# Two batches of the third normalisation moved into the last units, with a new order of evictions, row copies and table decoding around stage two

### What does this kernel compute?

```python
x = x + ga * _L0_attn_ref(h, ...)                  # 16 heads, ALiBi
h = _layernorm(x, axis=-1) * (1 + cb) + sb
x = x + gb * _L0_ffn_ref(h, ...)
h = _layernorm(x, axis=-1) * (1 + ca) + sa         # layer 1: the third normalisation
x = x + ga * _L1_attn_ref(h, ...)                  # starts with the q, k, v projections
...
def _L0_ffn_ref(x, ...):
    amp = sigmoid(x @ amp_w + amp_b)
    ph = tanh(x @ ph_w + ph_b) * math.pi
    h = (cos(ph) + sin(ph)) * amp
    for l in range(2):
        e = h @ ent_w[l] + ent_b[l]
        h = _layer_norm(h + e @ ent_pw[l] + ent_pb[l], ln3_g[l], ln3_b[l])
        t = einsum('bsd,pdf->pbsf', h, path_w[l]) + path_b[l]
        h = _layer_norm(h + sum(t * (cos(phase[l]) + sin(phase[l]))), ln4_g[l], ln4_b[l])
    return h
...
# layer 1's feed-forward: weights are lut[idx], decoded to dense matrices by the kernel
```

### Which lines change?

- The third normalisation runs its first two batches one by one. VectorE takes batch 0's statistics before those of unit 14 and batch 1's before those of unit 15, with batch 0's modulation right behind; it took both before unit 15's, and both modulations after the last `gated`. Batch 0 is transposed into banks 0 and 1, batch 1 into banks 2 and 3 (before, both into banks 2 and 3). GpSimd and ScalarE take the batches one by one too, and PE transposes batch 0 as soon as its x is written.
- `z` of the last batch puts its amplitude half into banks 6 and 7 and its phase half into 2 and 3; the amplitude half no longer waits for batch 2's evictions, the phase half does.
- ScalarE's `bias_row` is split: the copies of rows 0 and 1 stand before batch 2's sigmoids, the rest between batch 2's sigmoids and tanhs. VectorE takes `row_mean(0)` and `row_mean(1)` before `weight_lo(0)` and `wrap(1)`. Rows 2 and 3 go through bank 7.
- `decode_last(1)` leaves the step after the last head; the same four operations (`decode_late(v, 1)`) stand on VectorE just before the low halves of the first projections.

```diff
@@ LayerNorm: statistics, modulate, inverse, split_lo, scalar and tensor alike
-        def modulate(self, v, b0):
-            for sl in range(2):
+        def modulate(self, v, b0, slots=(0, 1)):
+            for sl in slots:
                 b = 2 * b0 + sl
                 for c in range(KT):
                     v.wait_ge(self.turned, 2 * KT + KT * b + c + 1)
                     v.wait_ge(self.lo, KT * b + c + 1)
-                    v.tensor_scalar(self.tq[sl][:, c, :], self.banks[2 * b0 + c][:, :],
+                    v.tensor_scalar(self.tq[sl][:, c, :], self.banks[KT * b + c][:, :],
...
-    ln2 = LayerNorm("ln2", xq3, tq3, bank[2:4] + bank[6:8], 1, CA, SA)
+    ln2 = LayerNorm("ln2", xq3, tq3, bank[0:4] + 2 * bank[6:8], 1, CA, SA)
...
     def z_bank(b, j):
-        return bank[(0, 1, 2, 3)[j] if b < LASTB else (2, 3, 6, 7)[j]]
+        return bank[(0, 1, 2, 3)[j] if b < LASTB else (6, 7, 2, 3)[j]]
+
+    def row_out(i):
+        return bank[4 if i < 2 else 7][0:1, i % 2 * D:(i % 2 + 1) * D]
@@ GpSimd, in the loop over units
+                if u >= NU - 2:
+                    early = u - (NU - 2)
+                    ln2.inverse(g, 0, (early,))
+                    g.wait_ge(ln2.rstd, early + 1)
+                    part = slice(early * TB, (early + 1) * TB)
+                    g.tensor_tensor(mean[:, part], mean[:, part], rstd[:, part], ALU.mult).then_inc(s_nmr2, 1)
                 g.wait_ge(s_ve, u + 1)
                 g.tensor_tensor(rstd[:, tiles], vareps[:, tiles], mhalf[:, tiles], ALU.pow).then_inc(s_rs, 1)
...
-                if u == NU - 2:
-                    ln2.inverse(g, 0)
-                    for b_ in range(2):
...
@@ ScalarE
-            bias_row(0, 1)
-            z_act(2)
+            bias_copy(0, 1)
+            z_act(2, (0,))
+            bias_hi(0, 1)
+            z_act(2, (1,))
             z_act(3)
...
-            ln2.scalar(act, 0)
+                ln2.scalar(act, 0, (b,))
@@ VectorE
                 if n == NSTEP:
                     decode_last(0)
-                    decode_last(1)
...
+            row_mean(0)
+            row_mean(1)
             weight_lo(0)
             wrap(1)
-            row_mean(0)
-            row_mean(1)
             row_lo(0)
             row_lo(1)
...
+                if u == NU - 2:
+                    ln2.free_slots(v)
+                if u >= NU - 2:
+                    v.wait_ge(s_xb2, u - (NU - 2) + 1)
+                    ln2.statistics(v, 0, mean, (u - (NU - 2),))
                 if u == NU - 1:
-                    v.wait_ge(s_xb2, 2)
-                    ln2.free_slots(v)
-                    ln2.statistics(v, 0, mean)
+                    ln2.modulate(v, 0, (0,))
                 statistics(u)
...
             gated(NU - 1)
-            ln2.modulate(v, 0)
+            ln2.modulate(v, 0, (1,))
...
+            decode_late(v, 1)
             projections(0)
@@ PE
                         elif b == LASTB:
-                            pe.wait_ge(s_act2, 4 * LASTB if w == 0 else 4 * (LASTB - 1))
+                            pe.wait_ge(s_act2, 4 * LASTB if w == 1 else 4 * (LASTB - 1))
...
                 if u == 1:
+                    pe.wait_ge(s_act2, 4 * B)
                     stage_row(2)
                     stage_row(3)
...
-                    if b == 1:
-                        pe.wait_ge(s_act2, 4 * B)
                     if b == 2:
+                        pe.wait_ge(s_rf, 2)
+                    if b == 3:
                         pe.wait_ge(s_rf, 4)
...
+            pe.wait_ge(s_xm, TB)
+            ln2.tensor(pe, 0, (0,))
             pe.wait_ge(s_xm, TB * 2)
-            ln2.tensor(pe, 0)
+            ln2.tensor(pe, 0, (1,))
...
+                if isinstance(b, int) and b == 0:
+                    pe.wait_ge(s_xm, TB * 3)
...
             pe.wait_ge(s_wlo3, WPIECES)
-            pe.wait_ge(s_xm, TB * B)
             projections(0)
             projections(1)
+            pe.wait_ge(s_xm, TB * B)
             ln2.tensor(pe, 1)
```

More of the change, by code:

```diff
@@ L256, in __init__ @@
         def __init__(self, tag, xq, tq, banks, layer, scale, shift):
-            self.xq, self.tq, self.banks = xq, tq, banks if len(banks) == 4 else 2 * list(banks)
+            self.xq, self.tq, self.banks = xq, tq, banks if len(banks) == 2 * B else B * list(banks)
             self.layer, self.scale, self.shift = layer, scale, shift
@@ L272, in vector, with statistics @@
             self.modulate(v, b0)
-        def statistics(self, v, b0, negative=None):
-            for sl in range(2):
+        def statistics(self, v, b0, negative=None, slots=(0, 1)):
+            for sl in slots:
                 b = 2 * b0 + sl
@@ L305, in gpsimd, with inverse @@
             self.split_lo(g, b0)
-        def inverse(self, g, b0):
-            for sl in range(2):
+        def inverse(self, g, b0, slots=(0, 1)):
+            for sl in slots:
                 b = 2 * b0 + sl
@@ L312, in inverse, with split_lo @@
                                 ALU.pow).then_inc(self.rstd, 1)
-        def split_lo(self, g, b0):
-            for sl in range(2):
+        def split_lo(self, g, b0, slots=(0, 1)):
+            for sl in slots:
                 b = 2 * b0 + sl
@@ L320, in split_lo, with scalar @@
                                     hT_hi[:, c, ds(b * S, S)], ALU.subtract).then_inc(self.lo, 1)
-        def scalar(self, act, b0):
-            for sl in range(2):
+        def scalar(self, act, b0, slots=(0, 1)):
+            for sl in slots:
                 b = 2 * b0 + sl
@@ L327, in scalar, with tensor @@
                     act.activation(hT_hi[:, c, ds(b * S, S)], self.tq[sl][:, c, :], ACT.Copy).then_inc(self.hi, 1)
-        def tensor(self, pe, b0):
-            for sl in range(2):
+        def tensor(self, pe, b0, slots=(0, 1)):
+            for sl in slots:
                 b = 2 * b0 + sl
@@ L336, in tensor @@
                             pe.wait_ge(self.xn, b * TB + t + 1)
-                        ins = pe.transpose(self.banks[2 * b0 + c][:, t * P:(t + 1) * P],
+                        ins = pe.transpose(self.banks[KT * b + c][:, t * P:(t + 1) * P],
                                            self.xq[sl][:, t, c * P:(c + 1) * P], ident[:, :])
@@ L1091, in _ @@
                                     ).then_inc(s_wlo3, 1)
-                if u == NU - 2:
-                    ln2.inverse(g, 0)
-                    for b_ in range(2):
-                        g.wait_ge(ln2.rstd, b_ + 1)
-                        part = slice(b_ * TB, (b_ + 1) * TB)
-                        g.tensor_tensor(mean[:, part], mean[:, part], rstd[:, part], ALU.mult).then_inc(s_nmr2, 1)
             ln2.split_lo(g, 0)
@@ L1229, in weight_hi, with bias_copy, bias_hi @@
                     act.activation(wst_hi[:, i, c, :], wst[i][:, c, :], ACT.Copy, scale=gain).then_inc(s_whi2, 1)
-            def bias_row(*two):
+            def bias_copy(*two):
                 act.wait_ge(s_rmm, two[-1] + 1)
                 for i in two:
-                    ps = w_bank(i)[0:1, i % 2 * D:(i % 2 + 1) * D]
                     if i > 1:
                         act.wait_ge(s_rlo, i - 1)
-                    act.activation(wrows[i % 2][:], ps, ACT.Copy, accum_out=rsum[:, i:i + 1]).then_inc(s_rf, 1)
+                    act.activation(wrows[i % 2][:], row_out(i), ACT.Copy, accum_out=rsum[:, i:i + 1]
+                                   ).then_inc(s_rf, 1)
+            def bias_hi(*two):
                 for i in two:
@@ L1293, in _ @@
                 if u == 0:
-                    bias_row(2, 3)
+                    bias_copy(2, 3)
+                    bias_hi(2, 3)
                 if WFIRST <= u < WFIRST + WPIECES:
@@ L1910, in stage_row @@
                 l = i // 2
-                out = w_bank(i)[0:1, i % 2 * D:(i % 2 + 1) * D]
+                out = row_out(i)
                 pe.wait_ge(s_wc, weight_done(i))
```

### What does the profiler show before the change?

The page is one execution under the profiler, slowest core; times in us unless marked ns, Lnnn a source line. Parts: engine busy times, 40 slices in busy tenths (PEclk is TensorE's granted clock), DMA queues, the critical chain, the costliest instruction groups (busy, mean ns, idle before and its releaser), DMA issues. The chain is left out here.

```text
span 957.6 us, 16709 instructions
## 1 busy us (share of the span) xinstructions
PE 882.5 (92%) x5373; PEld 516.0 (54%) x5373; DVE 759.9 (79%) x1813; ACT 599.5 (63%) x1410; POOL 668.1 (70%) x831
## 2 busy tenths in 40 slices
PE   6998999999999999999999998779995998879998
PEld 4654556655555655565555565425563554434555
DVE  6868998898899888988888997876888758873232
ACT  5788878868777877788677786355442455424321
POOL 2668898999899998999898897673563522355231
PEclk9999999999999999999999999889997899999999
DMA  9555555543344344444444445400781003400001
GB/s 339 174 114 141 127 115 134 116 78 72 72 84 78 69 76 82 78 70 76 78 71 74 83 77 150 138 1 1 156 147 34 1 1 88 88 23 1 23 22 44
DMA packets 223402, 81.33 MB, mean 85 GB/s; under 512 B 215717, under 2 KB 215897, under 8 KB 222425
## 3 DMA queue, kind: packets, MB, share of 16 engines
q1 hardware_dynamic: 223320, 80.33, 38.2%
HBM read 25.74 MB, written 2.12 MB: 29 GB/s over the span
## 5 line engine op out<-in xcount | busy, mean ns | idle before, releaser
L979 POOL TENSOR_TENSOR parts<-prob,parts 128x512 f16<-128x512 f32 (+3 forms) x256 | 247.1, 984 | 13.2 <-ACT parts L1165 3.1
L973 POOL TENSOR_SCALAR prob<-prob,sinv 128x512 f32<-128x512 f32 (+3 forms) x256 | 154.6, 604 | 64.6 <-DVE sinv L1505 44.3
L1174 ACT ACTIVATE prob<-prob,smin 128x512 f32<-128x512 f32 (+3 forms) x256 | 140.5, 550 | 49.4 <-DVE smin L1486 49.2
L1165 ACT ACTIVATE parts<-prob 128x512 f16<-128x512 f32 (+3 forms) x256 | 119.9, 468 | 59.3 <-POOL prob L973 49.7
L1486 DVE CUSTOM_DVE_ANT_0 prob<-bank,alibi 128x512 f32<-128x512 f32 (+3 forms) x256 | 110.9, 485 | 16.2 <-PE bank L99 10.7
L1888 PE MATMUL bank<-turned,v_hi 128*128 128x128 f16 (+3 forms) x512 | 102.6, 300 | 8.6 <-DMA turned<-parts 8.2
L99 PE MATMUL bank<-hT_hi,wqk_hi 128*128 128x512 f16 x256 | 97.8, 382 | 0.4 <-DVE hT_lo L538 0.3
L99 PE MATMUL bank<-hT_lo,wqk_hi 128*128 128x512 f16 x256 | 97.8, 382 | 0.0
L99 PE MATMUL bank<-hT_hi,wqk_lo 128*128 128x512 f16 x256 | 97.7, 382 | 0.0
L1442 DVE TENSOR_SCALAR onehot<-idx,entry,lutb 128x1072 f16<-128x1072 f16 x116 | 85.4, 777 | 0.0
L1401 DVE SCALAR_TENSOR_TENSOR q_lo<-bank,bcol,q_hi 128x512 f16<-128x512 f32 x64 | 47.9, 748 | 42.5 <-ACT q_hi L1127 42.2
(11 more groups left out here) (304 smaller groups left out, 2378.8 us busy)
## 6 DMA issues: line engine op xcount, KB each, us to landing
turned<-parts SPq DMA_TRANSPOSE x272, 2.9
stage<-in_wqk SPq DMA_DIRECT2D x8, 512.0 KB, 4.2
idx<-in_idx SPq DMA_DIRECT2D x1, 2144.0 KB, 14.4
stage<-in_wv SPq DMA_DIRECT2D x4, 512.0 KB, 5.9
stage<-in_wo SPq DMA_DIRECT2D x4, 512.0 KB, 4.0
gate<-gate_rows SPq DMA_DIRECT2D x4, 512.0 KB, 4.3
entpw<-in_entpw SPq DMA_DIRECT2D x2, 1024.0 KB, 5.5
entwT<-in_entwT SPq DMA_DIRECT2D x2, 1024.0 KB, 7.6
```

Source lines behind the costliest of these rows:

```text
L973: g.tensor_scalar(part, part, sinv[:, t:t + 1], PS, ALU.mult, ALU.mult).then_inc(s_norm, 1)
L979: g.tensor_tensor(prob_part(1, t), prob[:, SOFF[t]:SOFF[t] + (t + 1) * P], prob_part(0, t), ALU.subtract).then_inc(s_plo0, 1)
L1165: act.activation(prob_part(0, t), prob[:, SOFF[t]:SOFF[t] + (t + 1) * P], ACT.Copy).then_inc(s_phi0, 1)
L1174: act.activation(part, part, ACT.Exp, bias=smin[:, t:t + 1], scale=-1.0, accum_out=ssum[:, t:t + 1]).then_inc(s_exp, 1)
```

### How fast was the old version?

| what | before |
| --- | --- |
| time, median of 3 runs | 958.02 us (956.91 to 958.79) |
| time of the profiled execution | 959.38 us |
| its span | 957.6 us |
| PE busy | 882.5 us (92%) |
| VectorE (DVE) busy | 759.9 us (79%) |
| GpSimd (POOL) busy | 668.1 us (70%) |
| ScalarE (ACT) busy | 599.5 us (63%) |
| PE busy, 640 to 650 us | 7.72 us, granted clock 0.61 |
| PE busy, 720 to 730 us | 6.49 us, granted clock 0.98 |
| PE busy, 730 to 740 us | 4.65 us, granted clock 0.50 |
| PE busy, 740 to 750 us | 9.00 us, granted clock 0.66 |

### What was predicted before the run?

The prediction took VectorE's list to set the sine chain behind z and the tail's end, with PE full behind the decode. It summed 8.3 + 2 + 0.4 - 1 = 9.7 us, giving 948.3 us, range 944.5 to 952.5 us.

### Did it help?

New time over old: 0.9848, so faster.

| | before | after |
| --- | --- | --- |
| time, median of the runs of this comparison | 957.46 us (955.91 to 958.79, 4 runs) | 945.07 us (942.78 to 948.71, 4 runs) |
| ratio, 95% interval | | 0.9848 (0.9816 to 0.9881) |
| time of the profiled execution | 959.38 us | 948.71 us |
| its span | 957.6 us | 946.9 us |

The change makes the kernel faster by 1.5%, which is 14.6 us of 958.02 and puts it at 943.5 us (940.4 to 946.6). The two medians of the table stand 12.4 us apart, a ratio of 0.9871, which is a smaller gain but inside that interval.

What follows compares the result with a forecast made beforehand.

Steps and rivals of the forecast that it cites:

- a net 1 us: Decode move as a whole: 2 us gained at the last head less 1 us lost where it lands.
- The change around the last batch's z: Front: PE's 6.96 us wait and 2.6 us of half clock vanish; VectorE's list starts the units 8.3 us sooner.
- 2.6 us of half clock: Last batch's z: its first twelve matmuls, about 0.43 us apart instead of 0.215, speed up if PE stays busy.
- The decode at its old place: Behind the last head: 5.8 us of VectorE work leaves, but PE is full just behind, so 2 us gained.
- The decode at its new place: Before the first projections' low halves: VectorE has 6.4 us idle, the third normalisation's second half waits, 1 us lost.
- The tail: Gated products to last modulation: VectorE alone sets the end, only its 0.49 us gap goes, 0.4 us gained.

### Why was the prediction right in its direction and too small?

The kernel got faster as forecast, for the three places that the prediction named, but 943.5 us by the first comparison's ratio is 1 us under the range of 944.5 to 952.5 us. The miss is narrow: the median of those four runs, 945.1 us, and the second comparison's 946.9 us (of the same two kernels, measured once more) are inside. The mechanism that was missed is at the last attention head, and its size is far outside what was reckoned.

**The main cause.** Three stalls of PE were taken away, and no part alone is the whole. Moving the decode of table weights away from the last attention head, with nothing else changed, took 7.0 us off the way from there to ScalarE's first sigmoid. Reordering ScalarE's and VectorE's lists around the last batch's z took away PE's 7 us wait, and alone brought the first gated product of the last units 8.1 us nearer to the last head. Taking the third normalisation's first two batches one by one takes 2.4 us off the way from there to the first projection. In time the parts are worth 4.3 us (2.5 to 6.2), 5.0 us (2.6 to 7.3) and 4.3 us (1.8 to 6.8) alone, and 14.6 us (11.4 to 17.6) together, 11.1 us (6.1 to 16.1) when measured once more. The forecast had the second about right; the first, at a net 1 us, and the third, at 0.4 us, are what made it too small.

**The change around the last batch's z, sized at 8.3 us: right in the trace.** The prediction took PE's 6.96 us wait for the tanhs, held up by a row mean queued on VectorE, and 2.6 us of half clock, and let VectorE's list set the gain at 8.3 us. Alone, this part brought the first unit 8.3 us nearer and left 8.0 us in the trace at the end. That it came out so exactly is in part luck: PE then waited 1.84 us for GpSimd's half of the sines and not for VectorE's, and 0.5 us of the lead were there before this part begins. By time it was 5.0 us (2.6 to 7.3). The two profiled executions overstate it: this kernel's was 2.1 us under the median of its seven runs, the other's 1.4 us over the median of the kernel before.

**The decode at its old place, sized at 2 us: this is the step that failed.** It said that PE was full behind the decode, so that little would move. PE was full behind z, but not at the last head: VectorE's decode kept the head's low half waiting 4.5 us, PE was idle for 4.99 us, and then ran the head's output products at half clock, 0.42 us each where the undisturbed kernel has 0.27. With the decode moved and nothing else changed, the first sigmoid came 7.0 us nearer to the head and the kernel took 953.7 us in place of 958.7. The sum had 2 us where 7.0 were (5.8 to 7.0, by which of the four kernels that keep the decode there is compared). In time it is 4.3 us (2.5 to 6.2) alone. The rows that would have shown it are PE's own between 600 and 620 us, where only VectorE's groups had been read: the wait for `ctx_lo`, 5.0 us in one piece, is PE's second longest between 560 and 670 us. A group of VectorE with no idle time ahead of it was read by its own length, with little behind it to delay; it costs what waits behind it, and the clock too.

The granted clock shows the part that the clock had in it: 0.58 between 612 and 618 us before, 1.00 after, behind a gap of 4.99 us and of 0.48 us. Of the 7.0 us, 4.5 are the shorter wait, and 2.5 the faster way from PE's first matmul to the sigmoid (5.3 us before, 2.8 after). The Trainium skill, "TensorE: Matmul & The Clock Gate", section "What's actually happening", has the half rate (1.2 of 2.4 GHz) as the state in which activity is missing, and activity as what lifts it; the two windows agree.

**The decode at its new place, sized at 1 us: it costs 2.0 us.** It takes 8.3 us in the tail, where 5.8 us were reckoned from its old place, against 6.4 us of idle time that VectorE had there. With the decode alone put back in the changed kernel, it was 1.3 us ahead of the changed one behind the projections, though it had come 0.8 us later to the first gated product, and the two make 2.0 us (1.27 + 0.76). From the first projection to the last low half of the values, the kernel with the decode moved alone took 1.4 us more than the one before. Either number may hold some of the clock: with the tail alone changed the clock stayed full in that stretch, and it took 2.2 us less than with the decode put back, neither having a decode there.

**The tail, sized at 0.4 us: it gives 2.4 us.** The prediction had VectorE's last modulation set the start of the projections, as PE started 0.4 us behind it. The bracket on PE's row named another: GpSimd's low half of batch 0, 1.24 us. That half needed batch 0's modulation alone, which stood behind the last gated products. In the changed kernel it is done at 731.5 us, while the last modulation runs until 732.8 us, and PE starts at 731.60. That PE would stay cold for the projections came true: 0.63 us a matmul until 735.8 us, where it later takes 0.38. Two instructions that end close together were taken for cause and effect.

**What was not foreseen at all: the row products of stage two run at half clock.** These are the f32 products between the feed-forward's first two units. In the changed kernel PE reaches the first unit before the sines' low halves are there (2.29 us idle) and the row products before their weight is ready (1.66 us idle, 0.96 before); behind the second gap the clock is down, and the products take 7.3 us in place of 3.9. The halves come late because VectorE and GpSimd now work side by side: from the load of the sine table to the last half it takes 8.8 us in place of 5.7. GpSimd's gate products took 6.31 and 5.00 us, in place of 3.93 and 4.27, two of VectorE's sine products 2.35 us in place of 1.29, and VectorE's own half, which came last, 1.67 us where it takes 0.68 alone. The cold stretch takes 5.5 us back: with the gaps filled by matmuls whose result is thrown away, the row products took 3.9 us and the first gated product came at 99.4 us from the last head in place of 104.9.

Which of the two gaps brings the clock down was not tried. Both profiles of the change had the row products cold. With the change around z alone, or with the decode alone put back, the clock fell inside the first unit, behind one gap of 1.84 or 1.85 us, and was back for them; with the decode alone moved it was full for both. This offsets much of what the decode gives. The forecast was off by less than its parts, and that is luck: two terms were too small by 5.0 and 2.0 us, one loss by 1.0 us, and a loss of some 5 us was not in the sum. In time the filled kernel, 0.9859, wasn't shown to be faster than the changed one.

From the last head's high half to the first projection the trace balances: 7.0 (decode) + 9.8 (sine table load nearer by the change around z, 16.8 in all) - 2.4 (the first unit waits for the low halves and is 14.4 ahead) - 5.3 (row products and the units behind, 9.1 ahead) + 2.4 (tail) = 11.5 us nearer, and the trace has 135.1 - 123.6 = 11.5 us. The decode's landing leaves 9.9 of them. At the last addition the two profiles of the change have 12.8 and 9.6 us. Those 3 us between two executions of one kernel arise in the second layer, between 832 and 856 us, where the clock falls on other matmuls in each: around the end of the second attention the granted clock is 0.83 in one (825 to 835 us) and 0.67 in the other (826 to 836 us).

### What carries over to other kernels?

Work that an in-order engine does "in its free time" is free only if nothing behind it in the list is awaited: look for the next instruction that another engine waits for, and price the clock that PE loses in the wait with it. Read the releaser in the bracket, and don't take the engine that happens to end nearest; where the instruction waits for two engines, look up the end of both, as the bracket can name the wrong one (here GpSimd's half at 644.66 us, when VectorE's came at 645.20). Where two gains are stacked, look for the wait that each hides from the other: here the decode, worth 4.3 us alone, was worth about 2.8 us beside the others by time (the intervals overlap), and 0.8 us at the first gated product in the trace, since PE came so early that it ran into gaps and cooled.

### What did the runs show of the hardware?

Behind gaps of about 2 us the clock went either way. In the changed kernel PE was idle 2.29 us, busy 3.9 us at full clock, idle 1.66 us, and then at half clock for some 10 us. Windows of PE in that kernel (columns: window, length and busy time, granted clock, DMA share, GB/s):

```profile
647.00:649.00 2.00, 2.00 (x16) 1.00 0.00 0
649.00:651.00 2.00, 0.34 (x3) 0.98 0.00 0
651.00:653.00 2.00, 2.00 (x5) 0.50 0.00 0
...
659.00:661.00 2.00, 2.00 (x10) 0.50 0.14 30
661.00:663.00 2.00, 2.00 (x16) 0.96 0.54 101
```

PE is busy throughout from 651 us, and the clock is at its half level (1.2 GHz) until about 661 us. With the decode put back, one gap of 1.85 us stood ahead, and matmuls at half clock (0.42 us long in place of 0.27) ran from 651.4 to 654.6 us alone. In the tail the same kernel had 0.62 behind gaps of 0.47 and 1.84 us, and the one with the tail alone changed had 1.00 behind gaps of 0.47 and 1.83 us. So a gap of that length can cost the clock, and a single profile doesn't tell whether it will. In the changed kernel the f32 row products stood in the cold stretch, and took 3.4 us more for it.

The decode's additions of 128x1072 f16 took 2.75 and 2.86 us in the tail, where GpSimd was adding to x. In the same profile they took 0.72 and 0.71 us at 786 us, where GpSimd had nothing to do. Timeline of the kernel after, the two places:

```profile
735.63 5.32 POOL L1105 TENSOR_TENSOR x<-x,xnq 128x1024 f32<-128x1024 f32 x2
```

```profile
786.39 0.72 DVE L793 TENSOR_TENSOR wdec_hi<-wdec_hi,onehot 128x1072 f16<-128x1072 f16 x1
787.02 0.71 DVE L793 TENSOR_TENSOR wdec_lo<-wdec_lo,onehot 128x1072 f16<-128x1072 f16 x1
```

GpSimd paid too: its two additions took 5.32 us, and 4.64 us in the kernel before, which had no decode there. The Trainium skill, "SBUF — State Buffer", section "SBUF: two separate sides", says that a VectorE instruction with two SBUF inputs and a GpSimd instruction that reads SBUF share one pair of ports as an exclusive lock, so that the later one waits for the whole of the other. These rows agree: the additions were stretched by 2.0 and 2.2 us, about one GpSimd addition of 2.3 to 2.7 us.

Executions differ before they reach any changed instruction: the last head's high half began at 608.05 and 609.27 us in two profiles of one kernel, and between 605.89 and 610.63 us over the eight profiles here. A part worth 3 us is seen in distances from a common instruction, and hardly in the time.
